# Output and down projections with stationary weights, and everything behind attention laid out by feature

## The diff under test

Output projection: the stationary operand is now a 128x128 tile of `wo`, and the 512 tokens of both sequences stream (`k` is the tile of output features). The down projection does the same with the transformed `w2`. `o_hi` and `o_lo` get three slots. The residual comes by a second load `xt`, features on partitions; `add_attention`, the second norm and `finish` work by feature.

The second norm's mean and variance are now sums over partitions: the two feature tiles are added, split, and multiplied by a matrix of 1/256, which leaves the mean in every partition. The row of variances is moved by DMA to 128x4, raised to -1/2 on GpSimd, written to DRAM and read back spread over 128 partitions. The 16 transposes of the second norm go. The first half does this in units 10 to 13, the second between `up(0, 4)` and `up(1, 0)`. The last outputs are stored in four pieces of 256 KB, all by SyncE, where there were eight of 128 KB.

```diff
-            def project_out(u, b):
+            def project_out(u, k):
...
-                pe.wait_ge(o_lo_done, 2 * u + b + 1)
+                pe.wait_ge(o_lo_done, 2 * u + 2)
...
                 for h in range(2):
-                    w = slice(AT_O + (2 * p + h) * D, AT_O + (2 * p + h + 1) * D)
-                    for t in range(2):
-                        a = slice(t * P, (t + 1) * P)
-                        last = product(y_bank[b][:, t * D:(t + 1) * D], o_hi[:, b, h, a], o_lo[:, b, h, a],
-                                       w_hi[:, w], w_lo[:, w], p == 0 and h == 0 and t == 0,
-                                       p == PAIRS - 1 and h == 1 and t == 1, shared=True)
+                    at = AT_O + (2 * p + h) * D + k * P
+                    w = slice(at, at + P)
+                    last = product(o, w_hi[:, w], w_lo[:, w], o_both(o_hi, u, h), o_both(o_lo, u, h),
+                                   p == 0 and h == 0, p == PAIRS - 1 and h == 1)
...
-            def down(c, h, tiles):
+            def down(c, h, k):
...
+                last = product(down_bank[c][k][:], w2_tile(w_hi, k, h), w2_tile(w_lo, k, h),
+                               hid_hi[:, h, :], hid_lo[:, h, :], h == 0, h == HT - 1)
...
+            def average(dst, c, i):
+
+                pe.wait_ge(sum_lo_done, 2 * c + i + 1)
+                pe.matmul(dst, ones[:], sum_hi[c][i], start=True, stop=False)
+                return pe.matmul(dst, ones[:], sum_lo[c][i], start=False, stop=True)
...
             up(0, 3)
+            project_out(UNITS - 1, 0)
             project_out(UNITS - 1, 1)
...
+            up(0, 4)
+            transform(0)
+            transform(1)
+            average_second(0)
+            up(0, 5)
+            up(0, 6)
+            transform(2)
+            transform(3)
+            average_second(1)
+            up(0, 7)
             for k in range(KD):
-                pe.wait_ge(t_free, W2_TILES - KD + k + 1)
-                transpose_norm(t_bank[k], t_full, 3, k)
-            for tiles in ((0, 1), (2, 3)):
                 for h in range(HT):
-                    down(0, h, tiles)
+                    down(0, h, k)
...
+            def spread_deviation(c):
...
+                sp.dma_start(var_eps[:], sum_sb[c][0:1, 1, :]).then_inc(var_moved, 16)
+                sp.wait_ge(dev_done, c + 1)
+                sp.dma_start(rows[c].rearrange("(p j) -> p j", j=TT), rstd[:]).then_inc(dev_stored, 16)
+                sp.wait_ge(dev_stored, 16 * (c + 1))
+                sp.dma_start(sum_sb[c][:, 0, :], rows[c:c + 1, :].broadcast_to([P, TOK])).then_inc(dev_loaded, 16)
```

ScalarE's order in the second half:

```diff
             for n in range(4, HALVES * HT):
                 silu(n)
                 if n == 6:
                     high_t(2)
                     high_t(3)
                 high_hid(n)
                 if n == 4:
                     high_t(0)
                     high_t(1)
+                    square(1, 0)
+                    square(1, 1)
+                if n == 5:
+                    high_sum(1, 1)
                 if n == 7:
-                    high_t(4)
-                    high_t(5)
+                    high_xt(1, 0)
+                    high_xt(1, 1)
```

More of the change, by code:

```diff
@@ L98, in turned, with spread @@
 def turned(u):
-    c, p = divmod(u, PAIRS)
-    return [("X", c + 1, k) for k in range(KD)] if p == PAIRS - 3 else []
+    return [("X", 1, k) for k in range(KD)] if u == PAIRS - 3 else []
+def spread(u):
+    return [("M", 0, 0)] if u == MEAN_UNIT else [("W", 0, 0)] if u == VAR_UNIT else []
 def last_reader(item):
@@ L116, in unit_chunk @@
             12: CHUNK_NO[("w1", 1)], 13: CHUNK_NO[("w3", 1)]}.get(u)
-LIN = START + [i for u in range(UNITS) for i in values(u)[:2] + queries(u) + values(u)[2:] + key(u) + turned(u)]
+LIN = START + [i for u in range(UNITS) for i in values(u)[:2] + (spread(u) if u == MEAN_UNIT else []) + queries(u)
+               + values(u)[2:] + key(u) + turned(u) + (spread(u) if u == VAR_UNIT else [])]
 LIN_NO = {item: n for n, item in enumerate(LIN)}
@@ L133, with build @@
 FIRST_UNIT = 5
-def build(nc, x, wk, wv, wq, wo, w1, w3, w2, cos, sin, decay, ident, hadamard, out):
+def build(nc, x, xt, wk, wv, wq, wo, w1, w3, w2, cos, sin, decay, ident, hadamard, rows, out):
     dram = {"wk": wk, "wv": wv, "wq": wq, "wo": wo, "w1": w1, "w3": w3, "w2": w2}
@@ L167, in build @@
         ident_sb = sb("ident_sb", [P, P])
-        had_raw = sb("had_raw", [P, P])
+        ones = sb("ones", [P, P], F32R)
         had = sb("had", [P, P], F32R)
@@ L191, in build @@
         xn_flat = xn[:, :, :].rearrange("p t d -> p (t d)")
+        xc = xn_flat.rearrange("p (k t) -> p k t", k=KD)
+        xt_sb = [x_sb[:, c * TT:(c + 1) * TT, :].rearrange("p t d -> p (t d)").rearrange("p (k t) -> p k t", k=KD)
+                 for c in range(HALVES)]
+        sum_sb = (xt_sb[1], qk)
+        sum_hi = [w_hi[:, AT_V + i * TOK:AT_V + (i + 1) * TOK] for i in range(2)], [p_hi[:, i, :] for i in range(2)]
+        sum_lo = [w_lo[:, AT_V + i * TOK:AT_V + (i + 1) * TOK] for i in range(2)], [p_lo[:, i, :] for i in range(2)]
         x_loaded = [sem(f"x_loaded{i}") for i in range(NSEQ)]
@@ L200, in build @@
         had_loaded = sem("had_loaded")
+        xt_loaded = [sem(f"xt_loaded{c}") for c in range(HALVES)]
         w_loaded = [sem(f"w_loaded{s}") for s in range(SLOTS)]
@@ L222, in build @@
         y_full, x2_done = sem("y_full"), sem("x2_done")
+        sum_done, sum_hi_done = sem("sum_done"), sem("sum_hi_done")
+        sum_lo_done, stat_full = sem("sum_lo_done"), sem("stat_full")
+        centred, squared, row_done = sem("centred"), sem("squared"), sem("row_done")
+        var_moved, dev_done = sem("var_moved"), sem("dev_done")
+        dev_stored, dev_loaded = sem("dev_stored"), sem("dev_loaded")
+        normed, xt_hi_done, xt_lo_done = sem("normed"), sem("xt_hi_done"), sem("xt_lo_done")
+        ones_set = sem("ones_set")
         up_full, silu_done, hid_done = sem("up_full"), sem("silu_done"), sem("hid_done")
@@ L269, in w2_part, with w2_tile, o_slot, o_both @@
             return w[:, AT_W2 + m * 512:AT_W2 + (m + 1) * 512]
-        def w2_tile(w, h):
-            return w[:, AT_W2:AT_W2 + 2 * CH].rearrange("p (c a d) -> p c a d", c=2, a=HT)[:, :, h, :]
+        def w2_tile(w, dc, h):
+            return w[:, AT_W2 + dc * CH + h * P:AT_W2 + dc * CH + (h + 1) * P]
+        def o_slot(u, b):
+            return 1 if b else 2 * (u % 2)
+        def o_both(o, u, h):
+            return o[:, 2:0:-1, h, :] if u % 2 else o[:, 0:2, h, :]
         @block.sync
@@ L321, in _ @@
             load_chunk(12)
-            for n in range(13, len(CHUNKS)):
-                load_chunk(n)
-            for n in (0, 1, 2, 3, 4, 6):
+            sp.wait_ge(xn_dve, TT)
+            load_xt(0)
+            sp.wait_ge(lin_full, LIN_NO[("X", 1, KD - 1)] + 1)
+            sp.dma_start(ident_sb[:], hadamard).then_inc(had_loaded, 16)
+            load_chunk(13)
+            spread_deviation(0)
+            load_chunk(14)
+            load_chunk(15)
+            sp.wait_ge(normed, KD)
+            load_xt(1)
+            spread_deviation(1)
+            for n in range(HALVES * KD):
+                c, k = divmod(n, KD)
                 sp.wait_ge(out_done, n + 1)
-                sp.dma_start(out[n], x_sb[:, n, :]).then_inc(stored, 16)
-            sp.wait_ge(stored, 16 * HALVES * TT)
+                sp.dma_start(out[c, k], xt_sb[c][:, k, :]).then_inc(stored, 16)
+            sp.wait_ge(stored, 16 * HALVES * KD)
         @block.tensor
@@ L363, in warm, with average_first, average_second @@
                     pe.matmul(bank[7][:], o_hi[:, 0, 0, 0:P], o_hi[:, 0, :, :], start=True, stop=True)
+            def average(dst, c, i):
+                pe.wait_ge(sum_lo_done, 2 * c + i + 1)
+                pe.matmul(dst, ones[:], sum_hi[c][i], start=True, stop=False)
+                return pe.matmul(dst, ones[:], sum_lo[c][i], start=False, stop=True)
+            def average_first(i):
+                item = (("M", 0, 0), ("W", 0, 0))[i]
+                if i == 0:
+                    pe.wait_ge(ones_set, 1)
+                average(lin_wait(item)[:], 0, i).then_inc(lin_full, 1)
+            def average_second(i):
+                pe.wait_ge(x2_done, KD * HALVES - KD + i + 1)
+                average(y_bank[i][:], 1, i).then_inc(stat_full, 1)
             def turn(i, k):
@@ L500, in transform @@
                 pe.matmul(t_bank[m % 2][:], had[:], w2_part(w_lo, m), start=False, stop=True).then_inc(t_full, 1)
-            def down(c, h, tiles):
+            def down(c, h, k):
                 pe.wait_ge(hid_lo_done, c * HT + h + 1)
[L505 to L517, removed]
+                if h == 0 and c == 0:
+                    pe.wait_ge(t_free, W2_TILES)
+                    if k == 0:
+                        pe.wait_ge(centred, 1 + KD)
+                    else:
+                        pe.wait_ge(row_done, 1)
```

(178 more changed lines are left out.)

101 lines of the change are left out of this document (42 added, 59 removed).

## What the kernel has to compute

```python
x = L0_attn_x                                   # (4, 256, 256): 1024 tokens of 256 features, float32
x = x + _L0_attn_ref(_layernorm(x), wq, wk, wv, wo)      # 16 heads of 128, 4 key/value heads, decayed causal scores
x = x + _L0_ffn_ref(_layernorm(x), W1, W2, W3)           # W2(fwht(silu(W1 x) * W3 x)), hidden width 1024
...
def _layernorm(x, axis=-1, eps=1e-05):
    m = jnp.mean(x, axis=axis, keepdims=True)
    v = jnp.var(x, axis=axis, keepdims=True)
    return (x - m) / jnp.sqrt(v + eps)
```

## Where the time went without the edit

| what | value |
|---|---|
| median of 3 runs | 268.05 us (267.92 to 268.21) |
| span of the profiled execution | 265.9 us |
| busy: TensorE / VectorE / ScalarE / GpSimd | 260.6 / 204.3 / 167.7 / 141.6 us |
| chain that ended last | TensorE 87%, VectorE 9% |
| matmuls in all | 1506 |
| waits of TensorE named in the trace | 1.3 us on GpSimd's first clearing, 0.9 us on a value projection |
| last output matmuls | ended within the slice 262 to 264 us |
| ScalarE copy or silu, 128x512 | 596 to 598 ns |
| GpSimd addition or subtraction, 128x512 | 1362 to 1390 ns |
| GpSimd inverse deviation, 128x4 | 1.02 us |
| VectorE, last four residual additions, 128x256 | begun at 262.21 us, 1.50 us busy |

### Its profile

How to read it: one execution, slowest core, us unless ns; L and a number is a source line. 1 busy time by engine, 2 the same in 40 slices (tenths; PEclk the granted TensorE clock), 3 DMA queues, 4 the chain that set the end, 5 groups by cost and what they waited for, 6 DMA issues and landing times.

```text
span 265.9 us, 4254 instructions
## 1 busy us (share of the span) xinstructions
PE 260.6 (98%) x1506; PEld 228.1 (86%) x1506; DVE 204.3 (77%) x339; ACT 167.7 (63%) x282; POOL 141.6 (53%) x102
## 2 busy tenths in 40 slices
PE   7998999999999999999999999999999999999995
PEld 6877788888989889788988889898898879988895
DVE  4999999999979898679899787995477984153333
ACT  3896997977897666655876868974362551043230
POOL 3067874878889366335687897899329100000000
PEclk9999999999999999999999999999999999999999
DMA  6952242032220000000020020200000001100002
GB/s 214 333 222 81 80 159 81 17 140 81 79 79 2 2 1 0 2 0 2 0 79 0 2 79 2 81 0 2 0 0 2 0 0 42 40 0 2 0 0 79
DMA packets 5779, 13.23 MB, mean 50 GB/s; under 512 B 640, under 2 KB 2816, under 8 KB 5760
## 3 DMA queue, kind: packets, MB, share of 16 engines
q1 hardware_dynamic: 5040, 12.26, 13.2%
q10 hardware_dynamic: 720, 0.72, 0.8%
HBM read 11.93 MB, written 1.05 MB: 49 GB/s over the span
## 4 chain that ended last, share of the span: by engine, by line
PE 87%; DVE 9%; issue 2%; ACT 1%; POOL 0%; DVEq 0%; POOLq 0%
PE bank L333 29%; PE bank L334 28%; PE bank L335 27%; PE bank L363 2%; PE bank L349 1%; DVE v_hid L1042 1%; DVE w_lo L1023 1%; DVE rope_b L1117 1%; DVE rope_a L1053 1%; DVE stats L978 1%; DVE rope_b L1061 1%; DVE x_sb L1141 1%; DVE xn L1009 1%; DVE xt_lo L1036 0%; DVE w_lo L1137 0%
## 5 line engine op out<-in xcount | busy, mean ns | idle before, releaser
L879 POOL TENSOR_TENSOR qk<-rope_a,rope_b 128x512 f32<-128x512 f32 x34 | 47.2, 1390 | 32.4 <-DVE rope_b L1061 32.2
L333 PE MATMUL bank<-xt_hi,w_hi 128*128 128x512 f32 x140 | 55.2, 395 | 1.0 <-DVE v_hid L1042 0.9
L334 PE MATMUL bank<-xt_lo,w_hi 128*128 128x512 f32 x140 | 54.7, 391 | 0.0
L335 PE MATMUL bank<-xt_hi,w_lo 128*128 128x512 f32 x140 | 54.5, 389 | 0.0
L886 POOL TENSOR_TENSOR q_hid<-qk,q_hid 128x512 fp32r<-128x512 f32 x29 | 39.2, 1362 | 9.5 <-ACT q_hid L691 9.4
L698 ACT ACTIVATE p_hi<-bank 128x512 fp32r<-128x512 f32 x48 | 28.7, 598 | 14.3 <-DVE bank L1093 13.3
L333 PE MATMUL bank<-w_hi,o_hi 128*128 128x256 f32 x128 | 36.2, 283 | 0.0
L334 PE MATMUL bank<-w_lo,o_hi 128*128 128x256 f32 x128 | 36.2, 283 | 0.0
L335 PE MATMUL bank<-w_hi,o_lo 128*128 128x256 f32 x128 | 36.2, 283 | 0.0
L1061 DVE TENSOR_TENSOR rope_b<-rope_b,sin_sb 128x512 f32<-128x512 f32 x40 | 36.0, 900 | 0.0
L1053 DVE TENSOR_TENSOR rope_a<-bank,cos_sb 128x512 f32<-128x512 f32 x40 | 27.4, 685 | 9.9 <-ACT rope_b L683 9.3
(11 more groups left out here) (90 smaller groups left out, 615.6 us busy)
## 6 DMA issues: line engine op xcount, KB each, us to landing
w_raw<-in_w SPq DMA_DIRECT2D x6, 512.0 KB, 3.2
decay_sb<-in_decay SPq DMA_DIRECT2D x4, 512.0 KB, 4.3
w_raw<-in_wo SPq DMA_DIRECT2D x4, 512.0 KB, 3.7
w_raw<-in_wq SPq DMA_DIRECT2D x3, 512.0 KB, 3.3
out<-x_sb SPq DMA_DIRECT2D x6, 128.0 KB, 1.8
w_raw<-in_wv SPq DMA_DIRECT2D x1, 512.0 KB, 5.6
x_sb<-in_x SPq DMA_DIRECT2D x2, 256.0 KB, 6.1
w_raw<-in_wk SPq DMA_DIRECT2D x1, 384.0 KB, 6.0
```

The source lines that it names most:

```text
L333: pe.matmul(o, a_hi, b_hi, start=first, stop=False, skip_group_check=shared)
L334: pe.matmul(o, a_hi, b_lo, start=False, stop=False, skip_group_check=shared)
L335: return pe.matmul(o, a_lo, b_hi, start=False, stop=last, skip_group_check=shared)
L879: pool.tensor_tensor(qk[:, r % 2, :], rope_a[:, r % 2, :], rope_b[:, r % 2, :], ALU.add).then_inc(rope_sum_pool, 1)
```

## Measured

The edit cost 9.1% of the run time.

The changed kernel took 292.52 us (median, 291.11 to 293.18) against 267.99 us before, a ratio of 1.0909 with a 95% interval of 1.0878 to 1.094. It is 24.5 us slower, where 2.1 us faster was forecast. The profiled execution spans 289.3 us against 265.9.

The account below looks back on a forecast made before the run. TensorE, busy 98% of the span, was taken as the bound. 268.05 - 4.3 (list) + 1.4 + 0.8 (waits) + 0.6 (end) = 266.5 us; likeliest 265.9 us because waits were probably put too long, range 263.8 to 268.0.

Parts of the forecast that it names:

- The saving on TensorE's list: Over the whole kernel: wide matmuls save 3.8 us and dropped transposes 1.3 and about 1.0, averages add 1.8; net 4.3 us.
- What comes back are waits of the second half: Claimed returning TensorE waits lie in the second half: 1.4 us at the second average, 0.8 us ahead of the up stage.
- The waits of the second half: Second half's norm: second average 1.4 us behind TensorE's arrival, then 0.8 us of waiting ahead of the up stage.
- the chain from the row's DMA to the spread deviation: Second norm: three DMAs, about 2 us each, with GpSimd's 1.0 us power between; with multiplications and splits about 11 us.
- The end: Kernel end: grows by 0.6 us, from a last addition of 0.7 against 0.4 us and a store twice as large.
- The strongest way to a slower kernel: Spread chain some 3 us late, by slow small DMAs and ScalarE's order, waits over 5 us: 269.5 us; slower 0.11.

## Review

### Why the prediction was wrong

The main cause of the 24.5 us is the second norm laid out by feature, carried out by GpSimd, VectorE and ScalarE in fixed queues: without it in either half, and with the splits of the first half's tokens a few instructions later, the kernel took 270.35 us and not 292.52. The first half's norm alone is 13.3 us of this (279.2 us without it).

- **The saving on TensorE's list** was put at 4.3 us: 3.8 us from 288 pairs of narrow matmuls replaced by wide ones, 2.3 us from the transposes, less 1.8 us for the averages. It came: 3.0 us by the undisturbed distances between starts, and 1.1 us of small holes beside the transposes. In the down stage 48 wide matmuls took 10.9 us where 96 narrow ones had taken 11.5, and the matmul counts (1506, then 1210) are those of the sum. This is read from traces; no run put the narrow matmuls back.
- **The step that failed** is the sentence "What comes back are waits of the second half". The first half's norm was put at nothing, and no reason was given; it cost 13.3 us. GpSimd got six more instructions of about 1.25 us there (two additions, two splits, two multiplications), in a queue in which rotated queries and low weight parts already stand. TensorE met the second average 5.4 us before its operand was there. In unit 14 it waited 5.2 us for a low part that stood behind the splits of the normed tokens on VectorE. Each hole let the granted clock fall to 1.2 GHz, which cost 1.7 and 1.9 us more. With the second average half a unit later it no longer waited and the kernel took 288.3 us; with the splits of the normed tokens moved behind those of the scores as well, 284.4 us. So the order of these two steps explains 8.1 us, and the rest of the norm's cost stays.
- **The operands' place** was not priced. The old path split each transposed tile out of PSUM. The new one subtracts, adds and multiplies between two SBUF tiles. In unit 14 two such subtractions took 3.84 us beside GpSimd's work; the old ones, from PSUM, took 1.27 us beside it, and the new ones of the second half, with GpSimd idle, 1.29 us. With the first half's norm left out, changing that one operand back to PSUM took the kernel from 279.2 to 274.7 us.
- **The waits of the second half** were put at 1.4 and 0.8 us, 2.2 together; they measured 4.5 us (1.5, 1.1, 0.5 and 1.5). No wait was forecast at the first average: the addition ahead of it had two SBUF operands and took 1.72 us beside GpSimd, and ScalarE put the sum's high part behind that of the transformed weights. The row of variances was read 3 us behind the second average, as forecast. The three DMAs took 2.5, 2.5 and 3.0 us against 2 each, so the chain from the row's DMA to the spread deviation was 9.2 us and not 7; with the multiplications and splits it was 12.0 us, where about 11 was put.
- **The wait for both sequences** was left out. The output projection used to start as soon as its own sequence's low part was there; now it needs both, and waits of 0.4, 1.2 and 0.9 us stand in the trace. The kernel without any second norm is still 2.4 us slower than before (ratio 1.0091), where the wide matmuls (3.8 us) and the transposes that went (2.3 us) promised 6.1 us less. In its trace four output projections wait 0.4, 1.2, 1.1 and 0.9 us, 3.6 us of the 7.1 us by which the waits between its matmuls grew; another 1.6 us is a wait for the splits of the first half's tokens. This is read from the trace: no run put the wait for one sequence back, and none pulled the rest apart. Nor did a run take the second norm out of the kernel before, so the 2.4 us are not the price of the layout alone.
- **The end** grew by 0.6 us, as forecast: from the last matmul's start to the end 2.93 us before, 3.56 us after.
- **The strongest way to a slower kernel** was seen as a late spread chain of the second half (269.5 us). The waits of the second half came to 4.5 us, but the larger loss lay in the other half, and the fall of the clock was not in the sum at all.

### What to carry to other kernels

Where one engine is busy 98% of the time and all the others work in fixed order just ahead of it, do not count on a saving of 0.013 us a matmul until every new instruction has been placed in its queue: ask for each what stands ahead of it, and when TensorE meets its result. Here a reduction chain between engines, added to save 16 transposes, replaced work that TensorE did almost without waiting by work that it waited for. Before work is moved from PSUM to SBUF operands, look at what GpSimd is doing at that moment; and price a long hole on TensorE with the half clock behind it, which here added 1.7 and 1.9 us to holes of 5.4 and 5.2 us.

### What the runs showed of the hardware

- 128x512 float32 subtractions on VectorE with two SBUF operands and GpSimd's instructions held each other up: two took 3.64 us beside GpSimd and 1.27 us with one operand in PSUM, at the same moment. GpSimd's two neighbours took 3.41 us in the first case and 2.53 us in the second. With two SBUF operands and GpSimd idle, two took 1.29 us. The Trainium skill, "SBUF — State Buffer", SBUF: two separate sides, describes this as an exclusive lock on a port pair, held for a whole instruction, which a VectorE instruction with two SBUF inputs contends for with a GpSimd instruction that reads SBUF; the runs agree.
- After TensorE stood idle for 5.4, 5.2 and 3.9 us the granted clock fell to 1.2 GHz, and wide matmuls then started 0.43 us apart for 3 to 5 us. With the hole of 3.9 us shortened to 1.6 us it stayed at 2.4 GHz. The length of the hole did not settle it alone: after 2.9 us idle in unit 14 the clock stayed at 2.4 GHz (only the splits moved), after 2.7 us in unit 14 (both moves) and after 2.0 us ahead of the second half's up stage (only the average moved) it fell to 1.2 GHz within 1.3 us of the next matmul's start.
- A DMA of 2 KB, 512 numbers from one row to 128 partitions, took 2.5 us from issue to landing in the second half (2.0 us in the first), and the spread of the row of deviations from DRAM over 128 partitions 3.0 us (3.3 us in the first).
